# A graph network on one core: VectorE instead of ScalarE makes the layers' one-hots, and block addresses come from a table

**Trace summary.** The page is one execution under the profiler, slowest core; times in us unless marked ns, Lnnn a source line. Parts: engine busy times, 40 slices in busy tenths (PEclk is TensorE's granted clock), DMA queues, the critical chain, the costliest instruction groups (busy, mean ns, idle before and its releaser), DMA issues.

```text
span 10761.6 us, 137184 instructions
## 1 busy us (share of the span) xinstructions
PE 4749.1 (44%) x27323; PEld 4216.7 (39%) x27324; DVE 3994.5 (37%) x13681; ACT 3909.3 (36%) x11178; POOL 6943.5 (65%) x7392
## 2 busy tenths in 40 slices
PE   3323222343322323342333332256666666667776
PEld 2222222232222222232222222256666666666665
DVE  2222222222222222222222222256556655568888
ACT  3333333333333333333333333322222222237777
POOL 5666666656666666656666666646666666658886
PEclk6555555566555555565555555677778777789998
DMA  3111111122111111121111111145555555544444
GB/s 81 45 46 45 45 46 45 46 59 51 45 45 46 45 46 46 45 65 47 46 45 46 45 46 45 46 139 149 146 147 148 148 147 147 146 132 138 138 139 133
DMA packets 918236, 875.96 MB, mean 81 GB/s; under 512 B 253109, under 2 KB 764001, under 8 KB 918175
## 3 DMA queue, kind: packets, MB, share of 16 engines
q0 software_dynamic: 239728, 516.96, 18.5%
q1 hardware_dynamic: 614765, 259.14, 8.7%
q10 hardware_dynamic: 63698, 99.36, 3.3%
HBM read 734.15 MB, written 137.96 MB: 81 GB/s over the span
## 4 chain that ended last, share of the span: by engine, by line
issue 26%; another core or an unknown queue 23%; DVE 20%; DVEq 17%; PE 11%; ACT 2%; DMA 0%; ACTq 0%; POOL 0%; SPq 0%; POOLq 0%
DVE agg L1585 8%; DVEq L1562 7%; DVEq L468 5%; DVE agg L1571 4%; PE psum L1251 4%; PE psum L1276 2%; DVEq L1580 2%; PE psum L1270 2%; DVE big L1818 2%; DVEq L1593 1%; DVE work L1692 1%; DVE work L1699 1%; PE psum L1178 1%; DVE work L1689 1%
## 5 line engine op out<-in xcount | busy, mean ns | idle before, releaser
L1178 PE MATMUL psum<-work,rows 128*128 128x128 f32 (+1 forms) x9408 | 2056.2, 394 | 4728.1 <-DVE agg L1585 2465.2
L766 POOL DMA_INDIRECT rows<-table_g,idx_now x3136 | 2966.9, 946 | 1688.0 <-issue 1061.4
L1178 PEld LDWEIGHTS psum<-work,rows 128*128 128x128 f32 x9408 | 1825.5, 284 | 4959.6 <-issue 2822.9
L1585 DVE TENSOR_TENSOR agg<-agg,psum 128x128 f32 x4704 | 1351.4, 287 | 5323.6 <-remote 3145.3
L933 ACT ACTIVATE work<-big,one_col 128x512 f32<-128x512 f32 x1176 | 817.9, 710 | 3315.9 <-remote 2837.2
L766 POOL DMA_INDIRECT rows<-in_x,idx_now x1568 | 1483.3, 946 | 799.3 <-issue 467.6
L923 ACT ACTIVATE big<-iota_w,rel_now 128x128 f32<-128x128 f32 (+1 forms) x4704 | 1501.6, 396 | 429.5 <-remote 345.0
L766 POOL DMA_INDIRECT rows<-table_p,idx_now x784 | 764.3, 975 | 480.8 <-SPq L599 254.9
L1010 ACT ACTIVATE work<-psum 128x256 f32<-128x256 f32 x784 | 295.2, 387 | 1864.9 <-remote 1129.9
L1251 PE MATMUL psum<-work 128*128 128x98 f32 x3168 | 624.3, 362 | 689.0 <-DVE work L1692 362.4
L1251 PEld LDWEIGHTS psum<-work 128*128 128x128 f32 x3168 | 569.5, 269 | 741.3 <-DVE work L1692 392.9
(11 more groups left out here) (211 smaller groups left out, 5718.4 us busy)
## 6 DMA issues: line engine op xcount, KB each, us to landing
rows<-x_of SPq DMA_DIRECT2D x415, 256.0 KB
rows<-table_g,idx_now POOLq DMA_INDIRECT x3136
work<-rel_rows ACTq DMA_DIRECT2D x196, 256.0 KB
x_of<-rows SPq DMA_DIRECT2D x196, 256.0 KB
big<-lo_rows ACTq DMA_DIRECT2D x208, 192.0 KB
x_of<-work SPq DMA_DIRECT2D x147, 256.0 KB
rows<-in_x,idx_now POOLq DMA_INDIRECT x1568
idx_now<-src_t SPq DMA_DIRECT2D x784, 4.0 KB
```

The lines of the kernel that those rows point to most:

```text
L766: pool.indirect_dma_start(out=to, out_offset=None, in_=table, in_offset=bass.IndirectOffsetOnAxis(ap=idx_now[:, at:at + 1], axis=0)) \
L1178: ins = pe.matmul(sums_at(q, t % QUAD)[:, 0:wide], ring[:, t, :], span_hot[q][:, t % QUAD, 0:wide], start=True, stop=True)
L1585: dve.tensor_tensor(to, to, sums_at(q, j)[:, 0:P], ALU.add).then_inc(added[j], 1)
```

**Starting point.**

| | us |
|---|---|
| time, median of 3 runs | 9324.56 (9323.96 to 9327.27) |
| span of the profiled execution | 10761.6 |
| GpSimd busy (POOL) | 6943.5 (65%) |
| TensorE busy (PE) | 4749.1 (44%) |
| VectorE busy (DVE) | 3994.5 (37%) |
| ScalarE busy (ACT) | 3909.3 (36%) |

**Computes.**

```python
# x (12500, 128) f32; src, dst (200000,) i32, dst sorted; LAYERS = 3
for l in range(3):
    agg = segment_sum(h[src], dst, n)              # h starts as x
    z = (1.0 + eps[l]) * h + agg
    hid = maximum(z @ W1[l] + b1[l], 0.0)
    h = hid @ W2[l] + b2[l]
x = layernorm(x + h)
# attention: scores of edges, then weighted sums
e = leaky_relu(concat(x[src], x[dst]) @ w, 0.2) @ a
att = exp(e) / segment_sum(exp(e), src, n)[src]
x = layernorm(x + segment_sum(x[src] * att, dst, n))
```

**Modification.** The one-hots of the layers are made by VectorE, a quad of four tiles in one comparison of an iota in PSUM (broadcast over the four tiles) with the tiles' relative targets (broadcast over 128); a second comparison of 128 columns serves the second window of a turn. They are made two quads ahead. ScalarE's loops over the one-hots go. A sum's region in PSUM is 128 columns wide, so that a quad fills one bank, with one more for the first tile of a turn. A semaphore `quads_summed` counts the quads of the layers, in place of `rows_used`, which begins at 0 in stage A. The window numbers are shifted left by 7 once before the layers and once before stage B into a table, `sums_at_win`, whose first word is at a multiple of 16 words in `big`; `sums_of` takes the loaded number as the address, in the layers and in stage B.

```diff
+        sums_from = (CHUNKS * PW - QROWS) // TPI * TPI
+        sums_at_win = big[0:1, sums_from:sums_from + QROWS].bitcast(i32)
...
+        iota_2 = ps[7][:, 0:2 * P]
...
+        def load_sums_at(first, n=HALF):
+
+            _, values = nc.values_load_multi_w_load_instructions(
+                sums_at_win[0:1, ds(first, n)], engines=(DVE_E,), min_val=0, max_val=(WINS - 1) * D,
+                skip_runtime_bounds_check_because="D times a tile's window, by its making")
+            return list(values)
+
+        def sums_at(q, j, wide=P):
+
+            if q == 0 and j == 0:
+                return ps[IN_HAND][:, 0:wide]
+            return ps[q][:, j * P:j * P + wide]
...
-                            pool.wait_ge(rows_used, USED - RING + no * T2 + lap * LAP + lane * HALF + j + QUAD)
+                            pool.wait_ge(quads_summed, no * QUADS2 + lap * (LAP // QUAD) + (lane * HALF + j) // QUAD + 1)
...
-                with act.Fori(0, TURNS2) as i:
-                    if l:
-                        act.wait_ge(span_ready, l * QUADS2 + i * IN_HAND)
-                    else:
-                        act.wait_ge(hot_ready, 2 + i * IN_HAND)
-                    act.activation(rel_now[:, :], rel_t[:, ds(i * TPI, TPI)], ACT.Copy, scale=-1.0).then_inc(rel_set, 1)
-                    act.wait_ge(rel_set, l * TURNS2 + i + 1)
-                    for q in range(IN_HAND):
-                        distances(i, q)
-                        if q >= 1:
-                            hots(i, q - 1)
-                    hots(i, IN_HAND - 1)
...
-                            pe.wait_ge(added[QUAD - 1], quad + 1)
-                            pe.wait_ge(hot_ready, quad + 3)
+                            pe.wait_ge(added[QUAD - 1], Q_USED + quad + 2 - IN_HAND)
+                            pe.wait_ge(hot_ready, Q_USED + quad + 2 - IN_HAND)
...
+            def scale_windows():
+
+                own.add(dve.tensor_single_scalar(sums_at_win, tile_win, D.bit_length() - 1, ALU.logical_shift_left))
+                own.wait()
+
+            scale_windows()
+
             def sums_of(window):
 
-                to = agg[:, ds(window * D, D)]
+                to = agg[:, ds(window, D)]
                 dve.lower_ap(to)
                 return to
...
+            def one_hots(q, first):
+
+                def wide(col, n):
+                    return col.rearrange("p (t o) -> p t o", o=1).to_broadcast([P, n, P])
+
+                if q == 0:
+                    dve.tensor_tensor(span_hot[q][:, 0, P:2 * P], iota_2[:, P:2 * P], rel_t[:, ds(first, 1)].to_broadcast([P, P]),
+                                      ALU.is_equal)
+                dve.tensor_tensor(span_hot[q][:, :, 0:P], iota_2[:, 0:P].rearrange("p (o n) -> p o n", o=1).to_broadcast([P, QUAD, P]),
+                                  wide(rel_t[:, ds(first, QUAD)], QUAD), ALU.is_equal).then_inc(hot_ready, 1)
+
+            def add_quad(q, value, sums_to, second_to):
+
+                dve.wait_ge(quads_summed, value)
+                if q == 0:
+                    dve.tensor_tensor(second_to, second_to, sums_at(0, 0, 2 * P)[:, P:2 * P], ALU.add).then_inc(seconds_added, IN_HAND)
+                    dve.wait_ge(seconds_added, value + IN_HAND - 1)
                 for j in range(QUAD):
...
+                    to = sums_to[(q % 2) * QUAD + j]
+                    if j:
+                        dve.wait_ge(added[j - 1], value)
+                    dve.tensor_tensor(to, to, sums_at(q, j), ALU.add).then_inc(added[j], 1)
+
+            def sum_turn(l, turn, hots_from):
+
+                values = [Q_USED + l * QUADS2 + turn * IN_HAND + q + 1 for q in range(IN_HAND)]
+                for value in values:
+                    dve.compute_val(value)
+                for h in range(2):
+                    windows = load_sums_at(turn * TPI + h * HALF)
+                    second = load_sums_at(turn + REAL, 1) if h == 0 else []
+                    sums_to = [sums_of(window) for window in windows + second]
+                    for q in range(2 * h, 2 * h + 2):
+                        dve.wait_ge(added[QUAD - 1], values[q])
+                        if q < hots_from:
+                            one_hots((q + 2) % IN_HAND, turn * TPI + (q + 2) * QUAD)
+                        add_quad(q, values[q], sums_to, sums_to[-1])
 
             def layer_sums(l):
 
-                with dve.Fori(0, TURNS2) as i:
-                    for h in range(2):
-                        windows = load_windows(i * TPI + h * HALF, DVE_E)
-                        second = load_windows(i + REAL, DVE_E, 1) if h == 0 else None
-                        for q in range(2 * h, 2 * h + 2):
-                            add_quad(l, i, q, windows, second)
+                dve.wait_ge(g_taken, 2 * QUADS)
+                dve.wait_ge(w21_taken, LAYERS - 1)
+                own.add(dve.tensor_copy(iota_2, iota_w[:, :]))
+                own.wait()
+                for q in range(2):
+                    one_hots(q, q * QUAD)
+                with dve.Fori(0, TURNS2 - 1) as i:
+                    sum_turn(l, i, IN_HAND)
+                sum_turn(l, TURNS2 - 1, 2)
...
+            scale_windows()
             dve.tensor_copy(hi_t, hi_t.bitcast(i32)).then_inc(hi_ready, 1)
...
-                windows = load_windows(added_next * HALF, DVE_E) if added_next is not None else None
+                windows = load_sums_at(added_next * HALF) if added_next is not None else None
```

More of the change, by code:

```diff
@@ L81 @@
 assert REAL <= T2 and REAL + SPLITS <= T and SPLITS >= WINS and REAL * P >= E and T2 <= QROWS and T2 % TPI == 0 and TAIL == RING and TPI == IN_HAND * QUAD
-FIRST_A = LAYERS * T2
+FIRST_A = 0
 FIRST_B = FIRST_A + T2
@@ L208, in gnn @@
         assert QUAD * ROW + QROWS <= 2 * T2
[L209 to L212, removed]
+        sums_from = (CHUNKS * PW - QROWS) // TPI * TPI
+        sums_at_win = big[0:1, sums_from:sums_from + QROWS].bitcast(i32)
+        assert max(6 * QROWS, rest_at + HI + P) <= sums_from
         e_src = rows[:, 0:QROWS].bitcast(i32).rearrange("p (r e) -> p r e", r=RG)
@@ L260, in gnn @@
         iota_f = iota_w[:, 0:P]
-        one_col = sb("one_col", [P, 1], f32)
-        rel_now = sb("rel_now", [P, TPI], f32)
         win_first = sb("win_first", [P, RG], f32)
@@ L373, in gnn @@
         mix_kept = sem("mix_kept")
-        rel_set = sem("rel_set")
-        span_ready = sem("span_ready")
         dst_in = sem("dst_in")
@@ L390, in gnn @@
         hot_ready = sem("hot_ready")
+        quads_summed = sem("quads_summed")
         rows_used = sem("rows_used")
@@ L459, in gnn, with load_windows @@
         USED = RING
+        Q_USED = RING // QUAD
         def stand_alone(eng):
             eng.sem_inc(passed, 1)
-        def load_windows(first, engine, n=HALF, of=tile_win):
+        def load_windows(first, engine, n=HALF):
             _, values = nc.values_load_multi_w_load_instructions(
-                of[0:1, ds(first, n)], engines=(engine,), min_val=0, max_val=WINS - 1,
+                tile_win[0:1, ds(first, n)], engines=(engine,), min_val=0, max_val=WINS - 1,
                 skip_runtime_bounds_check_because="a tile's window, by its making")
             return list(values)
-        def sums_at(q, j):
-            return ps[2 * q + j // 2][:, (j % 2) * 2 * P:(j % 2 + 1) * 2 * P]
+        def load_sums_at(first, n=HALF):
[7 more added lines that the diff above has]
+            return ps[q][:, j * P:j * P + wide]
         def n_chunks(b):
@@ L569, in used @@
                 def used(lap, lane):
-                    sp.wait_ge(rows_used, USED + no * T2 + lap * LAP + (lane + 1) * HALF)
+                    sp.wait_ge(quads_summed, Q_USED + no * QUADS2 + lap * (LAP // QUAD) + (lane + 1) * (HALF // QUAD))
                 with sp.Fori(0, LAPS2 - 1) as i:
@@ L912, in deviation @@
                 act.activation(std[:, s, 0:n], mean_var[:, s, 0:n, 1], ACT.Sqrt, bias=ln_eps[:, :]).then_inc(std_ready, 1)
[L914 to L934, removed]
-                with act.Fori(0, TURNS2) as i:
-                    if l:
-                        act.wait_ge(span_ready, l * QUADS2 + i * IN_HAND)
-                    else:
-                        act.wait_ge(hot_ready, 2 + i * IN_HAND)
-                    act.activation(rel_now[:, :], rel_t[:, ds(i * TPI, TPI)], ACT.Copy, scale=-1.0).then_inc(rel_set, 1)
-                    act.wait_ge(rel_set, l * TURNS2 + i + 1)
-                    for q in range(IN_HAND):
-                        distances(i, q)
-                        if q >= 1:
-                            hots(i, q - 1)
-                    hots(i, IN_HAND - 1)
-            act.sem_inc(hot_ready, 2)
-            act.wait_ge(g_taken, 2 * QUADS)
-            one_hots(0)
             for b in range(BLOCKS):
@@ L955, in _ @@
                 begin_next(0, b)
-            one_hots(1)
-            act.wait_ge(added[QUAD - 1], IN_HAND + 2 * QUADS2)
+            act.wait_ge(added[QUAD - 1], Q_USED + 1 + 2 * QUADS2)
```

(22 more changed lines are left out.)

**After the run.** The kernel needs nearly the same time, 0.17% less.

The changed kernel took 9311.1 us (median of 20 runs, 9306.49 to 9315.41) and the kernel before, beside it, 9326.72 us: a ratio of 0.9983, with a 95% interval of 0.9977 to 0.9990. That is 15.6 us, or 0.17%, less. The profiled execution of the changed kernel spans 9309.7 us, within 2 us of its time; that of the kernel before spanned 10761.6 us, so the two spans are not compared.

The account below looks back on a forecast made before the run. The prediction took GpSimd's gathers to bound the layers (0 us change) and VectorE to be fullest in the last stage. From 9324.56 us it took 15 us for the table and added 4 us for making it: about 9313 us, range 9220 to 9390.

Parts of the forecast that it names:

- Layers: 0 us: In the layers, the gathers are untouched and the work moved to VectorE stays hidden, so the time changes by 0 us.
- GpSimd's gathers set the pace there at 1.246 us each: In the layers, 0.946 us per gather plus 0.30 us of issue; 4704 of them take at least 5861 us.
- the longer 1.453 us of the first profile: In the layers, the profile's time per gather, 974 us of waits in all, was taken as a product of recording register instructions.
- ScalarE's 2.3 us per quad of four tiles: In the layers, the ScalarE work taken away was already hidden within the some 5.0 us in which a quad is gathered.
- VectorE's one-hots: In the layers, VectorE then has 7.9 us of work per 16-tile turn against 19.9 us of gathering, so it stays hidden.
- The price of the one-hots: In the layers, one 512-wide VectorE operation per quad costs 0.69 us, priced by a 516-wide one that also reads PSUM.
- The aligned, multiplied table should give back some 15 us: In the last stage, VectorE idles 60.9 us of 800 before the weights reading window numbers; the table saves some 15 us.
- VectorE for the fullest engine: In the last stage, VectorE was taken as the fullest engine, idling 60.9 us of 800 for issue before the weights.
- Making the table twice: Building the table of window numbers two times costs about 4 us.
- The way in which it was said to end slower: In the layers, slow register work leaves a quarter of VectorE's one-hots uncovered: 224 us, 9549 us; chance of slower 0.23.

**Why the time came out as predicted, and why the reason given for it was wrong.**

**The main cause of the 15.6 us is where the code of stage B lies, not what the diff says.** Stage B is the last stage, the weighted sums. VectorE's loop there jumps back 101 times, and the jump takes 0.306 us in the old place and 0.197 us in the new one. With nothing changed in the kernel before but 99 instructions ahead of that loop, which put it where the changed kernel has it, the additions of stage B, from the first to the last, took 1068.9 us instead of 1081.6 us: 12.7 us. The time fell by 9.4 us (9319.8 against 9329.17 us), since the 99 instructions are not all hidden themselves. With 29 instructions ahead of it in the changed kernel, which moved it away again, they went from 1066.2 to 1081.2 us, and the time from 0.9983 of the kernel before to 1.0002. The change put more instructions on VectorE ahead of stage B, and so moved its loop by 99 places in the list. The jump alone is 101 x 0.109 = 11.0 us of the 12.7 us; of the other 1.7 us the traces show one part in the instruction behind the jump (0.008 us a turn) and one in the loads of eight numbers, which take 606 ns in the old place and 599 ns in the new one. Place and new table together, 12.7 + 2.7 = 15.4 us, make up the 15.8 us by which the additions of stage B became shorter, to 0.4 us. Why one place is quicker than another stays open.

**"Layers: 0 us" was right.** The prediction held that GpSimd's gathers set the pace there at 1.246 us each, and that the longer 1.453 us of the first profile (1601.2 us, which the prediction rounds to 1602, over 1102 gathers) came from the recording. A second recording of the same kernel with three instructions added showed a span of 9325.5 us and 1.249 us from one gather's start to the next (median), and the changed kernel showed 1.249 us too. From the first gather of the layers to the end of the last it took 5966.8 us with the changed layers and 5968.4 us with the old ones in that second recording; single recordings differ by more than this. With the changed layers, but stage B put back in table and place, the kernel took 1.0003 of the time before. ScalarE's 2.3 us per quad of four tiles (four distances of 0.395 us and 0.717 us for the one-hots) were hidden, and so are VectorE's one-hots. That the first recording's waits belong to the recording is shown by the second; what in it slowed the register instructions to 0.7 us each, in stretches, is not.

**The price of the one-hots was right.** 0.69 us had been taken from an operation of nearly the same width that also reads PSUM; it measured 688 ns in the changed kernel.

**"The aligned, multiplied table should give back some 15 us" was the step that failed.** It rested on 60.9 us of idle time in 800 us before the weights, put down to reading the eight numbers; how much of that a better table gives back was not worked out. With the old table put back in the changed kernel the additions took 1068.9 us instead of 1066.2 us, so the table is worth 2.7 us; in another place of the loop it was worth 3.1 us. In the same place of the loop a load of eight numbers takes 598 ns from the unaligned table and from the aligned one, and most of it passes under VectorE's products: of the 0.57 us of idle time before the weights in the changed kernel, 0.13 us are the end of the load, and in the other 0.44 us VectorE goes through four or five register and semaphore instructions that the change leaves as they were. So 88.1 us of this idle time are left in 800 us, against 90.9 us in the second recording of the kernel before. The multiplication's 12 ns per address mostly pass while an addition runs. The step also took VectorE for the fullest engine there. By busy time in the first profile GpSimd was a little fuller (663.7 of the 800 us against 646.5 us), but VectorE waited for another engine for only 1.0 us of them, so its own time still counted.

**That the time came out within 2 us of the forecast is luck.** A term that nobody had put in, the place of the loop, had nearly the size of the one that failed: in place of 15 us for the table stood 2.7 us for the table and 12.7 us for the place.

**Making the table twice** was put at 4 us, with no working; the two instructions took 1.25 + 1.02 = 2.3 us.

The way in which it was said to end slower, one-hots left uncovered by slow register work, did not come about: in the 1600 us of the layers that were read, GpSimd waited for no other engine.

**What to carry to other kernels.**

A gain of a tenth of a per cent can belong to code that the diff does not touch: before such a gain is put down to the edit, look at the jumps of the loops in both traces, from the branch to the next instruction, and run the old kernel with empty instructions that bring its loop to the new place. Where one engine never waits for another, as GpSimd in the layers here, moving work between the others gave nothing, as long as it stayed covered. A profile whose span is 15% above the timed runs should be recorded once more before its waits are read.

**What the runs showed of the hardware that was not expected.**

The jump back of an unchanged loop takes VectorE 0.197 us in some places of the program and 0.29 to 0.34 us in others, and within one loop it is nearly always the same to 2 ns (99 or 100 of the 101 jumps of stage B). The loop of stage B, 84 instructions, was at 0.306 us where it began at instruction 1154, 1157 and 1189 of the program's list for VectorE (counted from 0), at 0.339 us at 1282, and at 0.197 us at 1253, in both kernels. Stage A's loop, 65 instructions, was at 0.197 us at 1005 and at 0.293 us at 1103, in the changed kernel. There it cost nothing that can be seen: from the first gather to the end of the last, that stage took 1993.4 us in the changed kernel and 1992.9 us in the second recording of the kernel before. The layers' loops of 42 and 46 instructions were at 0.197 us in every recording but the stretched first one, where some of their jumps took 1.4 us. The two quick places of the long loops are the two in which the loop contains a multiple of 256 of the list (1280, 1024); that is a pattern in seven cases, which the short loops of the layers do not share (most of them contain none and are quick), and no run tested it as a rule. What decides it stays open.

The Trainium skill, "Runtime: NRT & Kernel Launch", section "Instruction fetch mechanics", says that instructions are fetched in sequence in blocks of 256, and that a taken branch whose target is outside the present window of two blocks has to wait for a fetch. The traces agree in that a jump's price hangs on its place. They do not show that rule in the loops: the slow ones lie within one block of the list, if the blocks are counted from its start, and of the long ones the quick lie across two. One jump forward near the start, over some 200 instructions that never run, took 5.5 to 5.9 us in all eight recordings; what it waits for, no run here shows.
